# Adapter products in float32, passes and the high part of h on other engines, zeros prepared in other places, and no warm-up products on TensorE

**Profiler page.** The page is one execution under the profiler, slowest core; times in us unless marked ns, Lnnn a source line. Parts: engine busy times, 40 slices in busy tenths (PEclk is TensorE's granted clock), DMA queues, the critical chain, the costliest instruction groups (busy, mean ns, idle before and its releaser), DMA issues.

```text
span 113.5 us, 1266 instructions; the slowest of 8 cores (108.2 to 113.5 us)
## 1 busy us (share of the span) xinstructions
PE 99.8 (88%) x382; PEld 76.7 (68%) x382; DVE 86.0 (76%) x155; ACT 58.8 (52%) x94; POOL 36.4 (32%) x44
## 2 busy tenths in 40 slices
PE   5959999995779939999999999999999999999800
PEld 2328878974557417877888787887878887778500
DVE  0257468789379997699999999899999877663810
ACT  0644525117244405485867676675867676776000
POOL 1185030036002027090907345270907405040000
PEclk9999888888865885688888888888888888888885
DMA  2999964899100000000000000000000000000360
GB/s 77 268 264 300 287 182 146 223 237 249 52 0 3 0 0 0 0 0 0 0 3 6 0 0 0 0 0 0 0 0 0 0 6 3 0 0 3 132 229 23
DMA packets 3850, 7.64 MB, mean 67 GB/s; under 512 B 672, under 2 KB 1280, under 8 KB 3840
## 3 DMA queue, kind: packets, MB, share of 16 engines
q1 hardware_dynamic: 2656, 5.32, 16.9%
q10 hardware_dynamic: 864, 1.15, 3.5%
q0 software_dynamic: 320, 1.05, 3.2%
HBM read 6.46 MB, written 1.05 MB: 66 GB/s over the span
## 4 chain that ended last, share of the span: by engine, by line
PE 68%; DMA 11%; DVE 11%; issue 3%; POOL 1%; ACT 1%; DVEq 0%
PE psum L849 21%; PE psum L850 19%; PE psum L872 10%; PE psum L864 10%; DMA a_rows<-lora_a,rows 8%; PE psum L779 4%; DMA ints_sb<-ints 3%; DVE q_gu_sb L560 1%; PE psum L772 1%; DVE x_in L712 1%; PE psum L770 1%; PE psum L771 1%; DVE psum L647 1%; POOL a_rows L293 1%; DVE gu_sum L576 1%
## 5 line engine op out<-in xcount | busy, mean ns | idle before, releaser
L849 PE MATMUL psum<-y_hi,gu_w 128*128 128x512 f32 (+1 forms) x88 | 41.1, 467 | 4.7 <-DVE h_in L656 1.8
L850 PE MATMUL psum<-y_lo,gu_w 128*128 128x512 f32 (+1 forms) x88 | 39.7, 451 | 0.0
L413 ACT ACTIVATE psum<-psum,ratios 128x512 f32<-128x512 f32 (+1 forms) x33 | 21.8, 662 | 13.6 <-PE psum L850 13.6
L849 PEld LDWEIGHTS psum<-y_hi,gu_w 128*128 128x128 f32 (+1 forms) x88 | 19.7, 224 | 13.4 <-issue 3.5
L647 DVE TENSOR_SCALAR psum<-psum,ratios 128x512 f32<-128x512 f32 (+1 forms) x33 | 24.3, 751 | 5.1 <-PE psum L850 5.0
L315 POOL TENSOR_SCALAR gu_w<-gu_sum 128x1024 fp32r<-128x1024 uint8 (+1 forms) x11 | 11.3, 1032 | 35.9 <-DVE gu_sum L576 35.9
L850 PEld LDWEIGHTS psum<-y_lo,gu_w 128*128 128x128 f32 (+1 forms) x88 | 19.9, 226 | 3.9
L872 PE MATMUL psum<-x_lo,d_w 128*128 128x512 f32 (+1 forms) x44 | 18.9, 433 | 0.0
L864 PE MATMUL psum<-x_hi,d_w 128*128 128x512 f32 (+1 forms) x44 | 18.9, 433 | 0.0
L339 POOL TENSOR_TENSOR x_lo<-h_in,x_hi 128x512 fp32r<-128x512 f32 x10 | 12.8, 1281 | 9.0 <-ACT x_hi L429 8.4
L433 ACT ACTIVATE psum<-psum,ratios 128x512 f32<-128x512 f32 x20 | 12.9, 656 | 2.9 <-PE psum L872 2.9
(11 more groups left out here) (72 smaller groups left out, 101.1 us busy)
## 6 DMA issues: line engine op xcount, KB each, us to landing
x_in<-xT SPq DMA_DIRECT2D x4, 256.0 KB, 6.0
wc_in<-wcT ACTq DMA_DIRECT2D x4, 256.0 KB, 7.6
outT<-x_in SPq DMA_DIRECT2D x4, 256.0 KB, 2.4
q_gu_sb<-q_gu SPq DMA_DIRECT2D x4, 192.0 KB, 8.7
q_gu_sb<-q_gu SPq DMA_DIRECT2D x2, 304.0 KB, 7.7
zw_gu<-z_gu SPq DMA_DIRECT2D x1, 496.0 KB, 6.6
q_d_sb<-q_d SPq DMA_DIRECT2D x2, 224.0 KB, 6.9
zw_d<-z_d SPq DMA_DIRECT2D x1, 320.0 KB, 3.1
```

Source lines behind the costliest of these rows:

```text
L413: act.activation(gu_ps[0:n, bank, :], gu_ps[0:n, bank, :], ACT.Copy, scale=r_gu[0:n, m, 0, g:g + 1]).then_inc(gu_passed[bank], 1)
L849: pe.matmul(out, w, y_hi[:, g, :], start=(g == 0), stop=False, skip_group_check=(g > 0))
L850: pe.matmul(out, w, y_lo[:, g, :], start=False, stop=True, skip_group_check=(g > 0)).then_inc(gu_filled[bank], 1)
```

**Timings so far.**

- time, median of 3 runs: 114.49 us (114.28 to 115.74)
- the profiled execution's own time: 115.37 us
- its span, slowest core (core 3): 113.5 us, mean granted TensorE clock 0.809
- spans of all 8 cores: 108.2 to 113.5 us
- TensorE (PE) busy: 99.8 us, 88%
- VectorE (DVE) busy: 86.0 us, 76%
- ScalarE (ACT) busy: 58.8 us, 52%
- GpSimd (POOL) busy: 36.4 us, 32%
- share of PE in the chain that ended last: 68%

**Task.**

```python
# x (128, 32, 512); one adapter index per batch row; 32 adapters of rank 16
def cond(x, idx, W, b, A, B):                       # per token, float32
    return x @ W.T + b + 2.0 * ((x @ A[idx]) @ B[idx])
def dequant(qw, qz, sc, g_idx):                     # 4-bit words, groups of 128 rows
    return sc[g_idx] * (nibbles(qw) - (nibbles(qz) + 1.0)[g_idx])
def ffn(y):                                         # hidden 512, inner 1376
    inter = y @ dequant(gate_up)                    # (tokens, 2 * 1376)
    gate, up = inter[..., :1376], inter[..., 1376:]
    return (silu(gate) * up) @ dequant(down)
out = x + ffn(cond(x, ...))
```

**Change tried.** The adapter rows, the ranks and the adapter products stay in float32: one product instead of three, with no splits (`a_lo`, `b_hi`, `b_lo`, `ranks_hi` and `ranks_lo` go). The high part of h goes from ScalarE to GpSimd, and of the four down passes per tile ScalarE makes three and VectorE one (none for two tiles). The zeros are loaded in five pieces and unpacked in other places: gate-up tiles 0 to 6 and down groups 0 to 3 in the front, the rest in tiles 3 and 4. Integers for the gather come in a transfer of their own. The warm-up products and their memset go. The order of the down banks becomes 0, 3, 1, 2.

```diff
-WARM_PRODUCTS = 12
-EARLY = 3
+EARLY, PREPARED = 3, 2
+ZEROS_OF = [range(0, 3), range(3, 7), range(7, 11)]
+DOWN_ZEROS_OF = [range(0, 4), range(4, 10)]
-FIRST_HALF, SECOND_HALF = (0, 2), (1, 3)
+FIRST_HALF, SECOND_HALF = (0, 3), (1, 2)
+SCALAR_ONLY = (1, 2)
 # loads (SyncE)
-            load_z_gu(0, slice(0, EARLY * Z_WORDS))
+            sp.dma_start(ints_sb[:], ints).then_inc(ints_loaded, 16)
+            load_z_gu(0)
             load_q_gu(0, range(0, EARLY))
+            load_z_d(0)
+            load_z_gu(1)
             sp.wait_ge(b_loaded, 16 * LG)
-            load_z_d()
             load_q_d(0, range(0, EARLY))
-            load_z_gu(1, slice(EARLY * Z_WORDS, 2 * GU_GROUPS * GU_WORDS))
             load_q_gu(1, range(EARLY, 2 * EARLY))
             load_q_d(1, range(EARLY, FT - 1))
+            load_z_d(1)
+            load_z_gu(2)
 # GpSimd
-                    down_weights(0)
+                    gate_up_weights(2)
                     for m in range(1, FT):
                         if m + 2 < FT:
                             gate_up_weights(m + 2)
-                        down_weights(m)
+                        down_weights(m - 1)
+                        h_high(m - 1)
                         h_low(m - 1, (m - 1) % 2)
+                    down_weights(FT - 1)
 # ScalarE (y_high in the loop, h_high gone)
-            act.dma_start(ints_sb[:], ints).then_inc(ints_loaded, 16)
+            act.dma_start(adapter_ints_sb[:], adapter_ints).then_inc(adapter_ints_loaded, 16)
                         if 3 <= m < FT - 1:
-                            pass_down(m - 3, 1)
+                            for j in SECOND_HALF:
+                                pass_down(m - 3, j)
-                        if m >= 1:
-                            h_high(m - 1)
                         if 2 <= m < FT - 1:
                             pass_down(m - 2, 0)
+                            if m - 2 in SCALAR_ONLY:
+                                pass_down(m - 2, 3)
 # VectorE, front
+            check_groups()
             invert_scales()
-            for g in range(LG):
-                a_low(g)
...
+            prepare_gate_up_zeros(0)
+            sum_gate_up(0)
             count_odd()
-            b_low(0)
             ranks_masked(0)
-            b_low(1)
+            sum_gate_up(1)
             ranks_masked(1)
-            for g in range(LG):
-                ranks_low(g)
...
-            sum_gate_up(2)
+            prepare_gate_up_zeros(1)
+            prepare_down_zeros(0)
 # VectorE, tiles
-                        if m == 0:
-                            dve.wait_ge(z_d_loaded, 16)
-                            flip(zw_d[:, 0:D_GROUPS])
-                        if m == 1:
-                            dve.wait_ge(z_gu_loaded[1], 16)
-                            flip(zw_gu[:, EARLY * Z_WORDS:])
+                        if m == 0:
+                            y_low(KT - 1)
                         if m >= 1:
                             pass_up(m - 1, 2)
...
-                        if 1 <= m < FT - 2:
+                        if m + 2 < FT:
                             sum_gate_up(m + 2)
                         if m >= 1:
                             inner(m - 1)
+                            sum_down(m - 1)
-                        if m >= 3:
-                            pass_down(m - 3, 3)
-                        if 2 <= m < FT - 1:
-                            pass_down(m - 2, 2)
+                        if 2 <= m < FT - 1 and m - 2 not in SCALAR_ONLY:
+                            pass_down(m - 2, 3)
+                        if m == 3:
+                            prepare_down_zeros(1)
+                        if m == 4:
+                            prepare_gate_up_zeros(2)
 # TensorE
-            for i in range(WARM_PRODUCTS):
-                pe.matmul(gu_ps[:, i % 2, :], warm_operand[:, 0:P], warm_operand, start=True, stop=True)
...
             cond_high(3)
+            cond_low(2)
             for g in range(LG):
-                    mm = split_product(gu_ps[:, 2 + g, 0:LN], a_hi[:, g, part], a_lo[:, g, part],
-                                       x_hi[:, k, tokens], x_lo[:, k, tokens], k == 0, k == KT - 1)
+                    mm = pe.matmul(gu_ps[:, 2 + g, 0:LN], a_sb[:, g, k * P:(k + 1) * P],
+                                   x_in[:, k, g * LN:(g + 1) * LN], start=(k == 0), stop=(k == KT - 1))
-            cond_low(2)
-            cond_low(3)
             pe.wait_ge(odd_made, 1)
             ...
+            cond_low(3)
             def adapters_up(j):
                 for g in range(LG):
-                    mm = split_product(down_ps[:, j, tokens], b_hi[:, g, part], b_lo[:, g, part],
-                                       ranks_hi[:, tokens], ranks_lo[:, tokens], False, g == LG - 1)
+                    mm = pe.matmul(down_ps[:, j, tokens], b_in[:, g, j * P:(j + 1) * P], ranks[:, tokens],
+                                   start=False, stop=(g == LG - 1))
```

More of the change, by code:

```diff
@@ L8 @@
 F32R = mybir.dt.float32r
-BF16 = mybir.dt.bfloat16
 I32 = mybir.dt.int32
@@ L45 @@
 BIAS = -16.0
-WARM_PRODUCTS = 12
-EARLY = 3
+EARLY, PREPARED = 3, 2
+ZEROS_OF = [range(0, 3), range(3, 7), range(7, 11)]
+DOWN_ZEROS_OF = [range(0, 4), range(4, 10)]
 GU_SLOTS, D_SLOTS, SUM_SLOTS, H_SLOTS = 6, 6, 3, 4
 N_GROUPS = KT + FT
[L53 to L56, removed]
+I_GROUP = 0
+I_COUNT = I_GROUP + N_GROUPS
 I_LAST = I_COUNT + N_GROUPS
@@ L80, in width, with adaln_ffn @@
     return min(P, F - m * P)
-FIRST_HALF, SECOND_HALF = (0, 2), (1, 3)
+FIRST_HALF, SECOND_HALF = (0, 3), (1, 2)
 OUT_ORDER = FIRST_HALF + SECOND_HALF
+LAST_BANK = OUT_ORDER[-1]
+SCALAR_ONLY = (1, 2)
 def group_of(m):
     return min(m, D_GROUPS - 1)
-def adaln_ffn(nc, xT, ints, wcT, columns, lora_a, lora_b, q_gu, z_gu, z_gu_rows, q_d, q_d_tail, z_d, z_d_rows,
+def adaln_ffn(nc, xT, adapter_ints, ints, wcT, columns, lora_a, lora_b, q_gu, z_gu, z_gu_rows, q_d, q_d_tail, z_d, z_d_rows,
               identity,
@@ L110, in adaln_ffn @@
         a_rows = sb("a_rows", [P, LG, D])
-        a_hi = sb("a_hi", [P, LG, KT * P], F32R)
-        a_lo = sb("a_lo", [P, LG, KT * P], F32R)
+        a_sb = sb("a_sb", [P, LG, KT * P])
         b_in = sb("b_in", [P, LG, D])
-        b_hi = sb("b_hi", [P, LG, D], F32R)
-        b_lo = sb("b_lo", [P, LG, D], F32R)
         ranks = sb("ranks", [P, TOKENS])
-        ranks_hi = sb("ranks_hi", [P, TOKENS], F32R)
-        ranks_lo = sb("ranks_lo", [P, TOKENS], F32R)
         q_gu_sb = sb("q_gu_sb", [P, GU_BYTES // 4], U32)
@@ L137, in adaln_ffn @@
         ints_sb = sb("ints_sb", [P, INTS], I32)
+        adapter_ints_sb = sb("adapter_ints_sb", [P, LG + 1], I32)
         ident = sb("ident", [P, P])
@@ L150, in adaln_ffn @@
         h_hi, h_lo = x_hi, x_lo
-        warm_operand = gu_sum[:, 0, :].bitcast(BF16)
         rank_mask = columns_sb[:, C_MASK:]
@@ L169, in adaln_ffn @@
         gu_ps, down_ps = psum[:, 0:KT, :], psum[:, KT:, :]
-        ints_loaded, columns_loaded, ident_loaded = sem("ints_loaded"), sem("columns_loaded"), sem("ident_loaded")
+        adapter_ints_loaded, ints_loaded = sem("adapter_ints_loaded"), sem("ints_loaded")
+        columns_loaded, ident_loaded = sem("columns_loaded"), sem("ident_loaded")
         x_loaded = [sem(f"x_loaded{k}") for k in range(KT)]
@@ L175, in adaln_ffn @@
         b_loaded = sem("b_loaded")
-        z_gu_loaded = [sem(f"z_gu_loaded{i}") for i in range(2)]
-        z_d_loaded = sem("z_d_loaded")
+        z_gu_loaded = [sem(f"z_gu_loaded{i}") for i in range(3)]
+        z_d_loaded = [sem(f"z_d_loaded{i}") for i in range(2)]
         q_gu_loaded = [sem(f"q_gu_loaded{i}") for i in range(3)]
         q_d_loaded = [sem(f"q_d_loaded{i}") for i in range(3)]
-        warm_step, warm_zeros, dve_step = sem("warm_step"), sem("warm_zeros"), sem("dve_step")
+        warm_step, dve_step = sem("warm_step"), sem("dve_step")
         rows_made, odd_made, odd_filled, odd_taken = (sem("rows_made"), sem("odd_made"), sem("odd_filled"),
@@ L186, in adaln_ffn @@
         wc_lo_made = sem("wc_lo_made")
-        a_turned, a_hi_made, a_lo_made = sem("a_turned"), sem("a_hi_made"), sem("a_lo_made")
-        b_hi_made, b_lo_made = sem("b_hi_made"), sem("b_lo_made")
+        a_turned, a_made = sem("a_turned"), sem("a_made")
         ranks_filled, ranks_made = sem("ranks_filled"), sem("ranks_made")
-        ranks_hi_made, ranks_lo_made = sem("ranks_hi_made"), sem("ranks_lo_made")
         cond_filled, y_hi_made, y_lo_made = sem("cond_filled"), sem("y_hi_made"), sem("y_lo_made")
@@ L232, in q_of, with zeros_words @@
             return q_gu_sb[:, gu_words(m)].bitcast(dt).rearrange("p (g n) -> p g n", g=GU_GROUPS)
+        def zeros_words(tiles):
+            return slice(tiles.start * Z_WORDS, min(tiles.stop * Z_WORDS, 2 * GU_GROUPS * GU_WORDS))
         def z_of(m, dt):
@@ L250, in load_q_gu, with load_z_gu, load_z_d @@
                                  ).then_inc(q_gu_loaded[i], 16)
-            def load_z_gu(i, words):
+            def load_z_gu(i):
```

(153 more changed lines are left out.)

26 lines of the change are left out of this document (removed).

**Outcome.** New time over old: 0.9045, so faster.

The changed kernel takes 104.24 us (median of 5 runs, 103.92 to 104.51), against 114.89 us for the kernel before in the same rounds: ratio 0.9045, interval 0.8975 to 0.9114, so 9.6% faster. Executions that were markedly slower than the fastest of their kernel, or had one die slower than the other, are left out of this ratio.

The account below looks back on a forecast made before the run. TensorE was taken to set the end once tiles flow. Moved zeros minus 5.5 to 6, slow first products plus 1, float32 products plus 1 to 2, shorter handovers minus about 1: about minus 4, 110.8 us, between 107.8 and 114.0.

Parts of the forecast that it names:

- taking a pass from VectorE buys nothing: In the tiles: taking a 747 ns pass per tile from VectorE gains nothing, since TensorE is busy throughout.
- 0.26 us per product: In the tiles: products about 0.26 us apart at clock 0.81; eleven tiles of 24 products are 69 us.
- The zeros of tiles 0 and 1: Between 30 and 50 us: moving VectorE's unpacking of zeros that TensorE waits for gives minus 5.5 to 6 us.
- some 8 us: Loss in the tiles of the kernel before: they took 78 us, against 69 us for their products.
- The front: Before the first tile: it pays for slow first products and float32 products, with some given back by shorter handovers.
- slow first products: In the front: without warm-up, first products run near 600 ns, much hidden behind loads, leaving plus 1 us.
- float32 products at 0.4 to 0.55 us: In the front: each replaces three split products at 0.13 us apart, plus 1 to 2 us over 16 products.
- shorter handovers: In the front: handovers without splits give back about 1 us.
- The way to the other side: Denser products get a lower clock, or a float32 product exceeds 1 us, delaying the first tile 5 us: about 115.5 us.

**Why the prediction failed: right way, less than half the size.**

The forecast was 110.8 us, minus 4; it became minus 10.7, outside the range.

**The main cause.** VectorE's queue no longer holds up TensorE in the tiles in which it also unpacks zeros: the zeros are unpacked elsewhere, and passes (the multiplications of a bank by a ratio of scales) have left VectorE. That is worth about 9 us at full clock, and the higher clock is the rest. The stretch from the first tile's start to the last product's end shows it, read from the timelines of all cores of one execution of each kernel:

| | first tile to last product, us |
|---|---|
| before, the four cores at a mean clock of 0.83 or less | 77.5 to 79.0 |
| before, the four cores at 0.94 or more | 75.4 to 75.9 |
| before, without warm-up products (all cores at 0.95 or more) | 75.1 to 76.1 |
| changed | 66.8 to 66.9 |
| changed, zeros unpacked in tiles 0 and 1 again | 70.9 to 71.8 |
| changed, down pass back on VectorE and high part of h on ScalarE | 70.4 to 71.6 |

The changed kernel gains 8.2 to 9.3 us there over the kernel before on cores at the higher clock; putting the zeros back takes 4.0 to 4.9 of them, putting the pass and the high part of h back 3.5 to 4.7. In whole times the two cost 4.2 us (108.43 against 104.24 us) and 4.9 (109.16 us), and taking the warm-up from the kernel before gains 2.3 (115.4 to 113.1 us). These are 11.4 us, against 10.7 measured with the change (11.2 with the 115.4 us that the kernel before took beside these runs). Single steps need not add up exactly. The float32 adapter products, the order of the down banks and the order of the loads were not tried alone; the sums leave little for them.

**The step that failed most was "taking a pass from VectorE buys nothing".** It was read from the slowest core at a clock of 0.81, where TensorE was busy 10 us in 10, and TensorE was taken to go on setting the pace. It does not at full clock. With the warm-up alone removed all cores were granted 1.00 from 50 to 100 us, products stood 0.23 us apart where they were dense, and VectorE at 9.6 to 9.7 us in 10 was the limit. With one more pass per tile on VectorE the changed kernel took 109.62 us, 5.4 more. Whether the pass is worth nothing at 0.81 was not tried. The profile before had said so: cores 0, 1, 6 and 7, at 0.94 or more, showed TensorE at 9.0 to 9.5 us in 10 and VectorE at 9.5 to 9.7 between 60 and 80 us, but they weren't the slowest. Core 0:

```profile
60.00:70.00 10.00, 9.05 (x39) 6.72 (x38) 9.60 (x17) 6.56 (x11) 4.25 (x4) 1.00 0.00 0
```

**The clock was carried over as fixed.** The sum used 0.26 us per product. In the changed kernel every core was granted 1.00 from 30 to 90 us, and the products stand 0.23 us apart. Two runs suggest that this took the time out of the range: with the warm-up products put back, two of six runs had two or four cores of one die at 0.82 to 0.83 and took 108.58 and 109.4 us, inside the forecast's 107.8 to 114.0, while the other four took 104.35 to 105.28. Clock and VectorE hang together, as three profiled executions show (slowest cores; 264 products in the tiles, at the spacing of each clock):

| | first tile to last product | products alone | the rest |
|---|---|---|---|
| before | 28.3 to 107.3 us: 79.0 | 264 x 0.26 = 68.6 | 10.4 |
| before, no warm-up | 29.5 to 105.2 us: 75.8 | 264 x 0.23 = 60.7 | 15.1 |
| changed | 29.2 to 96.1 us: 66.9 | 60.7 | 6.2 |

The clock alone shortens the products by 7.9 us, but 4.7 of them turn into waits, and the later start of the first tile takes 1.2. So the higher clock was worth about 2 us in the old schedule, and 4 to 5 in the new one (104.24 against 108.58 and 109.4 us): only with VectorE relieved does it become time.

**The zeros of tiles 0 and 1 were sized about right.** 5.5 to 6 us were expected of moving them; undoing it costs 4.2 us, through two waits of 2.3 and 2.1 us and some 10 us at half clock around them. The forecast's own figures give a larger loss than its "some 8 us": 78 less 69 is 9, and 10.4 by the table above.

**The moves come as pairs.** Two moves belong together, a third down pass per tile to ScalarE and the high part of h to GpSimd. With neither moved the kernel took 109.16 us, with the high part of h alone moved to GpSimd 109.62, with the third down pass alone moved to ScalarE 106.93 (TensorE then waits 1.2 us for ScalarE), with both 104.24. The pass brings the gain, and the move of h makes room for it on ScalarE; GpSimd had the room (43% busy after).

**The front came out about as forecast.** The terms add up to plus 1 to 2 (slow first products, float32 products at 0.4 to 0.55 us, shorter handovers); on the slowest cores the first tile starts 0.9 us later, and the median of the eight cores moves by 0.3, from 28.4 to 28.7 us. One execution spreads its cores over 2 us there, so the sum is not contradicted, and not confirmed closely either. A float32 product of 256 columns measured 0.43 us: two instructions 0.22 apart.

**The way to the other side** was that a denser stream would be granted a lower clock, or that a float32 product would cost over 1 us; it cost 0.43. With the clock the opposite happened. In 27 runs of the changed kernel and its variants and of the kernel before, all without warm-up products, no core's mean clock was under 0.93; of the 14 runs beside them of the kernel before, which has the warm-up products, 11 had cores at 0.83 or less. The Trainium skill, "TensorE: Matmul & The Clock Gate", section "Seeing it yourself", speaks of a peak-current limiter that takes a whole die to 13/16 of the clock once three of its cores run dense products, and advises to budget that for all-core dense products. The level fits 0.81; the rest does not fit here: all eight cores held 1.00 with 43 to 45 products per 10 us from 60 to 90 us, and before, cores 0 (0.963) and 3 (0.809) of one die differed. By that rule the changed kernel's products alone would have taken 68.6 us in the tiles, more than the 66.9 us that the tiles took in all; the measurement decides.

**What to carry to other kernels.**

Before writing that one engine makes relief of another worthless, read the same stretch on a core at another clock: the limit can change sides. Put extra work of a nearly full engine in stretches where its usual work is light, and take regular work off exactly the tiles that must hold it; with the zeros back in tiles 0 and 1, two waits of 4.4 us in all left 31 products, or 7.1 us, missing at 50 us, since TensorE ran at half clock for some 10 us around them. Warm-up products are to be judged by the granted clock of all cores in the body of the kernel, not by the first products.

**What the hardware showed unexpectedly.**

Twelve products of zeros in the first 6 us went with a lower clock in the whole rest of an execution: in the kernel before, core 3 was granted 0.81 from about 12 us to the end outside the dips to 0.50, and without them all cores stayed at 1.00 outside the dips. With the new schedule cores held 0.82 to 0.83 in 2 of 6 runs with the twelve, and in none of 5 without. They do not settle it alone, since 3 of 14 runs of the kernel before had them and no such core. How they bring it stays open; they were only taken away and put back.

The granted clock does not show a slow start. In the changed kernel the page grants full clock from 7 to 12 us, yet four products took 2.08 us there against 1.07 from 14 us on: the pace of 1.2 GHz and that of 2.4 GHz, after an engine that had done nothing until then. The spacing of the products has to be read beside it.
